# Three attentions on eight cores: PSUM split into 2 banks of scores and 4 of maxima, one maximum per key chunk for both heads, softmax per head

## The chip, the cores and the metric

The kernel runs as one program on the 8 NeuronCores of one Trainium2 chip. Each core computes 128 of the 1024 output tokens; the cores exchange nothing. The metric is device time of the slowest core in microseconds (us). Names used: TensorE (PE, with PEld for its weight loads), VectorE (DVE), ScalarE (ACT), GpSimd (POOL), SyncE (SP).

## What is computed

A transformer block followed by one more cross attention, all in width 128 with 16 heads of 8 values:

```python
def mha(q, k, v):                       # 16 heads, d = 8
    scores = jnp.einsum('bqhd,bkhd->bhqk', qh, kh) / jnp.sqrt(jnp.asarray(d, q.dtype))
    attn = jax.nn.softmax(scores, axis=-1)
    out = jnp.einsum('bhqk,bkhd->bqhd', attn, vh)
...
h = mha(q, k, v) @ self_o_w + self_o_b            # self attention over 1024 tokens ("own")
x = x + h * gate_msa
...
h = mha(q, k, v) @ cross_o_w + cross_o_b          # over 6404 context rows ("cross")
x = x + h
...
h = jax.nn.gelu(h @ mlp_w1 + mlp_b1) @ mlp_w2 + mlp_b2
x = x + h * gate_mlp
...
scores = jnp.einsum('bqhd,bkhd->bhqk', q, k) / jnp.sqrt(jnp.float32(dh))   # again over 6404 rows ("last")
attn = jax.nn.softmax(scores, axis=-1)
return x_q + (out @ Wp + bp)
```

## The kernel before, in words

Each core runs three attentions in a row: `own` (1024 keys), `cross` and `last` (6404 keys each). Heads go in 8 pairs. The first head of a pair lies on the lower 64 rows of TensorE's array, the second on the upper 64 (`rows_of(half)`), and a product takes 51 rows.

**Maxima.** The softmax needs the largest score of each query ahead of its exponentials. So all scores are computed twice. The first time, keys are the moving operand: an *event* (`event`) is one matmul of one head with one chunk of 512 keys into a bank of PSUM (L978), which VectorE reduces to one number per query (L755). Two banks (`M_BANK` 4 and 5) alternate, so TensorE may be two events ahead. For pair 0 of an attention an event is two chunks, 1024 wide, in the banks of the scores. When a pair's chunks are through, VectorE takes the maximum of the partial ones (L763), cuts it into three bf16 parts (`cut_maxima`, L774 to L781), TensorE turns them into rows (a *turn* event, L963) and VectorE copies them beside the queries (L748, L749). The second product then yields scores less their maximum.

**Batches.** A batch `g` is 4 tiles of 128 keys of a pair. `scores(g)` makes 8 matmuls, 4 tiles x 2 heads interleaved (L994), into two banks; batches alternate between banks 0, 1 and 2, 3. ScalarE's `exps(g)` reads both banks in one instruction of 1024 columns (L565). `sum_values(g)` multiplies the result by the values and adds up in bank 6 (L1010). `scores(g)` waits for `exps(g-2)`. `cross` and `last` have 13 batches to a pair and 104 in all, `own` has 2 and 16. After a pair ScalarE copies the sums out (L570).

**Order.** Each engine has its own queue, written out by hand, and takes it in order. TensorE's loop over `g` in `attend` is: at most one event, `scores(g+1)`, another event, side work, further events, `sum_values(g)`. How far events run ahead is set by `events_upto`: `OWN_AHEAD` is 5 events, `AHEAD` is 8, and in `cross` and `last` the lead grows by one event a batch over the first 8 batches (the ramp). `BEHIND` says after how many chunks of the following pair the turn of a pair stands.

**Side work.** `BESIDE` hangs other steps on batches: in `own` the keys (L919 on TensorE, then L514 and L522 on ScalarE) and values (L929, then L534) of the last six chunks of `cross`; in `cross` those of `last` with their normalisation on VectorE. GpSimd splits the keys (L465 to L469) and they travel through DRAM into the layout of the pairs. `cross` can't start before its keys have landed.

## Time and profile before

| | us |
|---|---|
| median of 3 runs | 528.4 (528.15 to 529.23) |
| the profiled execution | 526.2 |
| its span, slowest core (core 3) | 524.4 |
| busy: TensorE, VectorE, ScalarE, GpSimd | 439.1, 389.0, 304.6, 97.2 |
| chain that ended last: TensorE, VectorE, DMA, ScalarE | 56%, 28%, 6%, 4% |

The eight cores span 518.5 to 524.4 us. `own` runs from about 54 to 108 us, `cross` from 119 to 328, `last` from 345 to 519. Busy times are unions, so matmuls that run side by side count once. The chain of waits is followed back from the last instruction: at each step to what released it.

### The profile page before, as it was taken

To read this page: it belongs to the slowest core of one execution; us is meant where nothing else is said; L and a number is where in the kernel's file an instruction comes from. 1 tells how busy PE (TensorE), PEld (TensorE's weight loads), DVE (VectorE), ACT (ScalarE), POOL (GpSimd) and SP (SyncE) were. 2 spreads that over 40 slices of the span, in tenths; PEclk is the share of its full clock that TensorE was granted. 3 is DMA by queue.
4 is the path that set the end of the run, shared out by engine and by line. 5 is a ranking of instruction groups with operands and counts; after the bars stand their busy time and mean duration, and the time that the engine had idled before them with its cause. 6 is when DMAs were issued, how large, how long until landed. Compare 5 with 4: busy or idle time off the path is not lost.

```text
span 524.4 us, 11137 instructions; the slowest of 8 cores (518.5 to 524.4 us)
## 1 busy us (share of the span) xinstructions
PE 439.1 (84%) x4526; PEld 205.3 (39%) x4526; DVE 389.0 (74%) x904; ACT 304.6 (58%) x381; POOL 97.2 (19%) x119
## 2 busy tenths in 40 slices
PE   1396599838889999999999988466999999999975
PEld 1374144313333444444444443321234444444432
DVE  4956879546877989899999850358769999999910
ACT  1375167612334767686777778221337677677685
POOL 5702055421300323122222221000000000000000
PEclk9998589866755999999999999655559999999999
DMA  7839425974100618636311003993006525600000
GB/s 232 274 89 161 132 59 130 177 167 104 60 1 20 101 48 145 122 75 121 77 52 42 31 31 65 138 142 49 2 1 95 79 43 71 96 3 1 1 2 6
DMA packets 16443, 42.57 MB, mean 81 GB/s; under 512 B 3668, under 2 KB 9816, under 8 KB 14728
## 3 DMA queue, kind: packets, MB, share of 16 engines
q1 hardware_dynamic: 14984, 36.94, 35.7%
q0 software_dynamic: 1408, 4.92, 3.8%
q8 instruction: 36, 0.59, 0.5%
q14 instruction: 15, 0.12, 0.1%
HBM read 31.16 MB, written 10.69 MB: 80 GB/s over the span
## 4 chain that ended last, share of the span: by engine, by line
PE 56%; DVE 28%; DMA 6%; issue 4%; ACT 4%; SPq 1%; POOL 0%; POOLq 0%; ACTq 0%; DVEq 0%
PE ps L1010 19%; DVE max_part L755 18%; PE ps L978 16%; PE ps L994 9%; PE ps L919 5%; DMA cross_k_parts<-kp 4%; DVE xh L684 4%; PE ps L929 3%; ACT probs L565 2%; DMA x<-in_x_own 2%; PE ps L901 1%; PE ps L1021 1%; DVE max_parts L774 1%; PE ps L950 1%; DVE max_parts L781 1%
## 5 line engine op out<-in xcount | busy, mean ns | idle before, releaser
L755 DVE TENSOR_REDUCE max_part<-ps 128x1 f32<-128x512 f32 (+2 forms) x422 | 280.2, 698 | 45.3 <-PE ps L978 41.8
L565 ACT ACTIVATE probs<-ps 128x1024 f32<-128x1024 f32 (+1 forms) x224 | 224.4, 1009 | 119.2 <-PE ps L994 116.6
L978 PE MATMUL ps<-keys,cross_queries 51*128 51x512 bf16 (+1 forms) x208 | 80.0, 422 | 11.8 <-DVE max_part L755 7.4
L978 PE MATMUL ps<-keys,last_queries 51*128 51x512 bf16 (+1 forms) x208 | 83.0, 438 | 7.5 <-DVE max_part L755 6.6
L1010 PE MATMUL ps<-probs,last_values 128*17 128x256 f32 x816 | 69.4, 408 | 2.2 <-ACT probs L565 1.5
L1010 PE MATMUL ps<-probs,cross_values 128*17 128x256 f32 x816 | 69.6, 408 | 1.6 <-ACT probs L565 1.5
L994 PE MATMUL ps<-last_queries,keys 51*128 51x128 bf16 x816 | 61.4, 228 | 0.5 <-DVE last_queries L749 0.5
L994 PE MATMUL ps<-cross_queries,keys 51*128 51x128 bf16 x816 | 61.2, 228 | 0.0
L978 PEld LDWEIGHTS ps<-keys,cross_queries 51*128 51x128 bf16 x208 | 18.6, 95 | 73.2 <-DVE max_part L755 49.8
L994 PEld LDWEIGHTS ps<-last_queries,keys 51*128 51x128 bf16 x816 | 40.6, 98 | 10.1 <-issue 7.6
L994 PEld LDWEIGHTS ps<-cross_queries,keys 51*128 51x128 bf16 x816 | 40.6, 98 | 10.0 <-issue 7.3
L978 PEld LDWEIGHTS ps<-keys,last_queries 51*128 51x128 bf16 x208 | 18.7, 96 | 64.6 <-DVE max_part L755 57.5
L447 POOL TENSOR_TENSOR rstd<-mv,minus_half 128x4 f32<-128x4 f32 (+2 forms) x19 | 17.4, 917 | 126.9 <-DVE mv L675 126.9
L465 POOL TENSOR_TENSOR kr<-kf,kp 128x512 f32<-128x512 f32 (+1 forms) x19 | 21.0, 1104 | 84.2 <-ACT kp L522 84.2
L789 DVE TENSOR_REDUCE num<-ps 128x16 f32<-128x64 f32 x24 | 4.2, 215 | 42.8 <-PE ps L1021 42.8
L684 DVE TENSOR_SCALAR xh<-nat,mv,rstd 128x128 f32<-128x128 f32 (+1 forms) x59 | 34.3, 776 | 0.1
L514 ACT ACTIVATE kf<-ps,cols 128x512 f32<-128x512 f32 (+1 forms) x28 | 18.9, 674 | 17.8 <-PE ps L919 17.6
L1010 PEld LDWEIGHTS ps<-probs,last_values 128*17 128x17 f32 x816 | 14.0, 97 | 24.5 <-issue 17.1
L1010 PEld LDWEIGHTS ps<-probs,cross_values 128*17 128x17 f32 x816 | 14.2, 97 | 23.8 <-issue 14.6
L522 ACT ACTIVATE kp<-ps,cols 128x512 bf16<-128x512 f32 (+1 forms) x28 | 18.7, 668 | 5.6 <-DMA cross_k_parts<-kp 5.6
L469 POOL TENSOR_TENSOR kp<-kr,kp 128x512 bf16<-128x512 f32 (+1 forms) x19 | 21.0, 1108 | 1.5
L978 PE MATMUL ps<-keys,own_queries 51*128 51x512 bf16 x32 | 13.8, 476 | 8.3 <-issue 6.4
(124 smaller groups left out, 409.4 us busy)
## 6 DMA issues: line engine op xcount, KB each, us to landing
keys<-last_k_parts SPq DMA_DIRECT2D x48, 200.1 KB, 8.6
keys<-cross_k_parts SPq DMA_DIRECT2D x24, 200.1 KB, 6.9
cross_k_parts<-kp POOLq DMA_DIRECT2D x12, 384.0 KB, 7.8
last_k_parts<-kp SPq DMA_DIRECT2D x12, 384.0 KB, 3.7
keys<-cross_k_parts SPq DMA_DIRECT2D x24, 160.0 KB, 10.5
nat<-in_ctx SPq DMA_DIRECT2D x12, 256.0 KB, 3.0
w<-in_w SPq DMA_DIRECT2D x2, 960.0 KB, 14.4
keys<-own_k_parts SPq DMA_DIRECT2D x48, 32.0 KB, 2.8
```

The lines of the kernel that those rows point to most:

```text
L447: nc.gpsimd.tensor_tensor(rstd[:, slot, 0:tiles], mv[:, slot, 0:tiles, 1], minus_half[:, 0:tiles], ALU.pow).then_inc(sem("roots"), 1)
L465: nc.gpsimd.tensor_tensor(kr[:, i, r], kf[:, i, r], parts(0), ALU.subtract).then_inc(sem("pool_split"), 1)
L469: nc.gpsimd.tensor_tensor(parts(2), kr[:, i, r], parts(1), ALU.subtract).then_inc(split_done(c)[0], 1)
L514: nc.scalar.activation(kf[:, c.index % 2, 0:c.rows], ps[:, banks(c)[1], 0:c.rows], ACT.Identity, bias=KEYS[c.at.name][1])
L522: nc.scalar.activation(kp[:, c.index % STORES, SLOT_OF[0], 0:c.rows], ps[:, banks(c)[1], 0:c.rows], ACT.Identity, bias=KEYS[c.at.name][1]) ...
L565: nc.scalar.activation(probs[:, g % 2, :, 0:n, :].rearrange("p s t q -> p s (t q)"), src, ACT.Exp, scale=SCALE).then_inc(sem(f"{at.name}_e ...
L684: return nc.vector.tensor_scalar(target, source, mv[0:r, slot, t, 0:1], rstd[0:r, slot, t:t + 1], ALU.subtract, ALU.mult)
L755: nc.vector.tensor_reduce(max_part[:, p % 2, half, k:k + 1], src.rearrange("p b n -> p (b n)"), AX_X, ALU.max).then_inc(sem(f"{at.name}_ma ...
L919: nc.tensor.matmul(ps[:, banks(c)[1], 0:c.rows], KEYS[c.at.name][0], source(c)[:, 0:c.rows], start=True, stop=True).then_inc(sem("keyed"), 1)
L978: last = nc.tensor.matmul(ps[:, bank + k, 0:width], queries[at.name][rows_of(half), p, :], ring[n % SLOTS][rows_of(half), at.ring_at + c0: ...
L994: last = nc.tensor.matmul(ps[:, S_BANK + 2 * (g % 2) + half, n * P:(n + 1) * P], keys[rows_of(half), at.ring_at + t * P:at.ring_at + (t + ...
L1010: last = nc.tensor.matmul(ps[32 * n:32 * n + VW, O_BANK, 0:2 * P], values[at.name][:, t, p, :], probs[:, g % 2, :, n, :], start=(t < TILES ...
```

## The change

PSUM is dealt out anew: banks 0 and 1 hold scores, one for each head of a pair, and banks 2 to 5 hold products for the maxima in two groups of two. An event is now one chunk of 512 keys for both heads: two matmuls into two banks, and one VectorE reduction of 2 x 512 columns that writes two numbers. There are half as many of them. `exps(g, half)` is one ScalarE instruction of 512 columns for one head, and `scores(g, half)` waits for `exps(g-1, half)`, since the head has one bank. On TensorE one event is woven into the scores: those of head 0, the event's product of head 1, the scores of head 1, the event's product of head 0. The copy of a pair's sums now stands between the two exponentials of a batch. Leads are re-counted in double events (2 and 4, the ramp takes 4 batches), the turn stands after 1 or 3 chunks, and the last two cuts follow the third chunk. Other steps that used these banks move (`M_BANK + 2`).

```diff
--- before.py
+++ after.py
-S_BANK, M_BANK, O_BANK, X_BANK = 0, 4, 6, 7
+S_BANK, M_BANK, O_BANK, X_BANK = 0, 2, 6, 7
...
-OWN_AHEAD, AHEAD = 5, 8
+OWN_AHEAD, AHEAD = 2, 4
 PLACED = [[0], [1, 2, 3], [4, 5, 6, 7]]
-BEHIND = {"own": 3, "cross": 5, "last": 5}
+BEHIND = {"own": 1, "cross": 3, "last": 3}
+CUTS = [[0], [1], [2, 3]]
...
@@ -100,12 +101,10 @@
         self.events = []
         for p in range(PAIRS + 1):
             behind = 0 if p == 1 else BEHIND[name]
-            wide = 2 if p == 0 else 1
-            chunks = [("chunk", p, list(range(c, min(c + wide, self.chunks))), half)
-                      for c in range(0, self.chunks, wide) for half in range(2)] if p < PAIRS else []
-            turn = [("turn", p - 1, None, None)] if p else []
+            chunks = [("chunk", p, c) for c in range(self.chunks)] if p < PAIRS else []
+            turn = [("turn", p - 1, None)] if p else []
             self.events += chunks[:behind] + turn + chunks[behind:]
-        self.turn_at = [self.events.index(("turn", p, None, None)) for p in range(PAIRS)]
+        self.turn_at = [self.events.index(("turn", p, None)) for p in range(PAIRS)]
...
-        per_pair = 2 * self.chunks + 1
+        per_pair = self.chunks + 1
...
-            def exps(at, g):
-                act.wait_ge(sem(f"{at.name}_scored"), g + 1)
-                if g >= 2:
+            def exps(at, g, half):
+                act.wait_ge(sem(f"{at.name}_scored"), 2 * g + half + 1)
+                if g >= 2 and half == 0:
 
                     act.wait_ge(sem(f"{at.name}_summed"), g - 1)
                 n = len(at.batch_tiles(g))
-                src = ps[:, S_BANK + 2 * (g % 2):S_BANK + 2 * (g % 2) + 2, 0:n * P]
-                nc.scalar.activation(probs[:, g % 2, :, 0:n, :].rearrange("p s t q -> p s (t q)"), src, ACT.Exp,
-                                     scale=SCALE).then_inc(sem(f"{at.name}_exps"), 1)
+                nc.scalar.activation(probs[:, g % 2, half, 0:n, :].rearrange("p t q -> p (t q)"),
+                                     ps[:, S_BANK + half, 0:n * P], ACT.Exp, scale=SCALE
+                                     ).then_inc(sem(f"{at.name}_exps"), 1)
...
-                    exps(at, g)
+                    exps(at, g, 0)
                     if g and g % at.per_pair == 0:
                         sums_out(at, g // at.per_pair - 1)
+                    exps(at, g, 1)
...
@@ -750,17 +745,14 @@
                                           ps[HALF:HALF + PARTS, bank, 0:P // 2].bitcast(BF16)
                                           ).then_inc(sem(f"{at.name}_max_free"), 1)
                     return
-                k = chunks[0] // (2 if p == 0 else 1)
-                src = ps[:, bank:bank + n, 0:at.chunk_width(chunks[0])]
-                nc.vector.tensor_reduce(max_part[:, p % 2, half, k:k + 1], src.rearrange("p b n -> p (b n)"), AX_X, ALU.max
+                nc.vector.tensor_reduce(max_part[:, p % 2, :, c], ps[:, bank:bank + 2, 0:at.chunk_width(c)], AX_X, ALU.max
                                         ).then_inc(sem(f"{at.name}_max_free"), 1)
-                at_chunk = 2 * k + half
-                if p >= 2 and at_chunk < 4 and at is not OWN:
-                    cut_maxima(at, p - 1, at_chunk)
-                if chunks[-1] == at.chunks - 1 and half == 1:
+                if p >= 2 and c < len(CUTS) and at is not OWN:
+                    for j in CUTS[c]:
+                        cut_maxima(at, p - 1, j)
+                if c == at.chunks - 1:
                     dve.wait_ge(sem(f"{at.name}_max_free"), e + 1)
-                    nc.vector.tensor_reduce(neg_max[:, :], max_part[:, p % 2, :, 0:k + 1], AX_X, ALU.max, negate=True
+                    nc.vector.tensor_reduce(neg_max[:, :], max_part[:, p % 2, :, 0:at.chunks], AX_X, ALU.max, negate=True
                                             ).then_inc(sem(f"{at.name}_max_cut"), 1)
                     for j in range(4 if p in (0, PAIRS - 1) or at is OWN else 0):
                         cut_maxima(at, p, j)
...
@@ -951,21 +943,16 @@
                                                     start=(j == 0), stop=(j == PARTS - 1))
                     last.then_inc(sem(f"{at.name}_q_rows"), 1)
 
-            def event(at, e):
-                what, p, chunks, half = at.events[e]
-                bank, _ = at.maximum_bank(e)
+            def begin_event(at, e):
                 if e >= 2:
 
                     pe.wait_ge(sem(f"{at.name}_max_free"), e - 1)
+                what, p, c = at.events[e]
                 if what == "turn":
                     pe.wait_ge(sem(f"{at.name}_max_split"), p + 1)
-                    for s in range(2):
-                        last = nc.tensor.transpose(ps[HALF * s:HALF * s + PARTS, bank, 0:P // 2].bitcast(BF16),
-                                                   max_parts[:, p % 2, s, :], ident16[:, :])
-                    last.then_inc(sem(f"{at.name}_max_scored"), 1)
-                    return
-                n = PAIRS * at.index + p
-                if chunks[0] == 0 and half == 0:
+                elif c == 0:
+                    n = PAIRS * at.index + p
                     pe.wait_ge(sem(f"pair_loaded{n % SLOTS}"), 16 * 6 * (n // SLOTS + 1))
                     if at is CROSS and p < SLOTS:
                         pe.wait_ge(sem(f"cut_loaded{p}"), 16 * 6)
...
-                    c0, width = c * CHUNK, at.chunk_width(c)
-                    last = nc.tensor.matmul(ps[:, bank + k, 0:width], queries[at.name][rows_of(half), p, :],
-                                            ring[n % SLOTS][rows_of(half), at.ring_at + c0:at.ring_at + c0 + width],
-                                            start=True, stop=True)
-                last.then_inc(sem(f"{at.name}_max_scored"), 1)
-            def scores(at, g):
+            def half_event(at, e, half):
+                what, p, c = at.events[e]
+                bank = M_BANK + 2 * (e % 2)
+                if what == "turn":
+                    return nc.tensor.transpose(ps[HALF * half:HALF * half + PARTS, bank, 0:P // 2].bitcast(BF16),
+                                               max_parts[:, p % 2, half, :], ident16[:, :])
+                c0, width = at.ring_at + c * CHUNK, at.chunk_width(c)
+                return nc.tensor.matmul(ps[:, bank + half, 0:width], queries[at.name][rows_of(half), p, :],
+                                        ring[(PAIRS * at.index + p) % SLOTS][rows_of(half), c0:c0 + width],
+                                        start=True, stop=True)
+            def event(at, e):
+                begin_event(at, e)
+                half_event(at, e, 1)
+                half_event(at, e, 0).then_inc(sem(f"{at.name}_max_scored"), 1)
+            def scores(at, g, half):
                 p = g // at.per_pair
-                if g % at.per_pair == 0:
+                if g % at.per_pair == 0 and half == 0:
 
                     pe.wait_ge(sem(f"{at.name}_max_free"), at.turn_at[p] + 1)
-                if g >= 2:
-                    pe.wait_ge(sem(f"{at.name}_exps"), g - 1)
+                if g:
+                    pe.wait_ge(sem(f"{at.name}_exps"), 2 * (g - 1) + half + 1)
                 for n, t in enumerate(at.batch_tiles(g)):
-                    for half in range(2):
-                        last = nc.tensor.matmul(ps[:, S_BANK + 2 * (g % 2) + half, n * P:(n + 1) * P],
-                                                keys[rows_of(half), at.ring_at + t * P:at.ring_at + (t + 1) * P],
-                                                queries[at.name][rows_of(half), p, :],
-                                                start=True, stop=True)
+                    last = nc.tensor.matmul(ps[:, S_BANK + half, n * P:(n + 1) * P],
+                                            keys[rows_of(half), at.ring_at + t * P:at.ring_at + (t + 1) * P],
+                                            queries[at.name][rows_of(half), p, :], start=True, stop=True)
                 last.then_inc(sem(f"{at.name}_scored"), 1)
 
             def sum_values(at, g):
                 p = g // at.per_pair
-                pe.wait_ge(sem(f"{at.name}_exps"), g + 1)
+                pe.wait_ge(sem(f"{at.name}_exps"), 2 * g + 2)
                 if g == 0:
 
                     pe.wait_ge(sem(f"{at.name}_q_placed"), len(PLACED))
@@ -1047,13 +1042,24 @@
                             events(done + 2)
                         made = c.index + 1
                 events(at.first_events())
-                scores(at, 0)
+                for half in range(2):
+                    scores(at, 0, half)
                 finished = 0
                 for g in range(at.batches):
 
-                    events(min(done + 1, at.events_upto(g)))
+                    beside = done < at.events_upto(g) and g + 1 < at.batches and at.events[done][0] == "chunk" and (
+                        at.turn_at[(g + 1) // at.per_pair] < done)
+                    if not beside:
+                        events(min(done + 1, at.events_upto(g)))
                     if g + 1 < at.batches:
-                        scores(at, g + 1)
+                        scores(at, g + 1, 0)
+                        if beside:
+                            begin_event(at, done)
+                            half_event(at, done, 1)
+                        scores(at, g + 1, 1)
+                        if beside:
+                            half_event(at, done, 0).then_inc(sem(f"{at.name}_max_scored"), 1)
+                            done += 1
                     events(max(done, at.events_upto(g) - 1))
                     for what, c, _ in BESIDE[at.name][g]:
                         if finished and what == ("keys" if at is OWN else "turn"):
```

**TensorE in `own`,** one batch with the keys of a chunk as side work (L919) and the turn after it. Before:

```order
L978 MATMUL ps<-keys,own_queries 128x512 [waits own_max_free]
L994 MATMUL ps<-own_queries,keys 128x128 [waits own_exps]
L994 MATMUL ps<-own_queries,keys 128x128 x7
L978 MATMUL ps<-keys,own_queries 128x512 [waits own_max_free]
L919 MATMUL ps<-last_values,w 128x512 [waits values_out,ctx_t_loaded2]
L963 MATMUL ps<-ident,max_parts 3x128 [waits own_max_split,own_max_free]
```

Now (L990 are the scores, L971 the events, L911 the keys, L968 the turn):

```order
L990 MATMUL ps<-own_queries,keys 128x128 [waits own_exps]
L990 MATMUL ps<-own_queries,keys 128x128 x3
L971 MATMUL ps<-keys,own_queries 128x512 [waits own_q_placed,pair_loaded3,own_max_free]
L990 MATMUL ps<-own_queries,keys 128x128 [waits own_exps]
L990 MATMUL ps<-own_queries,keys 128x128 x3
L971 MATMUL ps<-keys,own_queries 128x512
L911 MATMUL ps<-last_values,w 128x512 [waits values_out,ctx_t_loaded2]
L968 MATMUL ps<-ident,max_parts 3x128 [waits own_max_split,own_max_free]
```

The keys still stand behind the scores of batch g+1. What those wait for has moved: the exponentials of batch g-1 before, those of batch g, head by head, now.

**ScalarE at the same place.** Before:

```order
L565 ACTIVATE probs<-ps 128x1024 [waits own_summed,own_scored]
L570 ACTIVATE sums<-ps 128x256 [waits own_summed]
L514 ACTIVATE kf<-ps,cols 128x512 [waits keys_split,keyed]
L522 ACTIVATE kp<-ps,cols 128x512 [waits cross_keys_stored2]
L565 ACTIVATE probs<-ps 128x1024 [waits own_summed,own_scored]
```

Now (L558 exponentials, L564 sums, L508 and L516 keys):

```order
L558 ACTIVATE probs<-ps 128x512 [waits own_summed,own_scored]
L564 ACTIVATE sums<-ps 128x256 [waits own_summed]
L558 ACTIVATE probs<-ps 128x512 [waits own_scored]
L508 ACTIVATE kf<-ps,cols 128x512 [waits keys_split,keyed]
L516 ACTIVATE kp<-ps,cols 128x512 [waits cross_keys_stored2]
L558 ACTIVATE probs<-ps 128x512 [waits own_summed,own_scored]
L558 ACTIVATE probs<-ps 128x512 [waits own_scored]
```

The sums moved in between the two halves of a batch; the keys stand behind both.

**TensorE in `last`, at a turn.** Before (the two events ahead of the turn are the fourth and fifth half chunks of the next pair; the cuts end after the fourth):

```order
L978 MATMUL ps<-keys,last_queries 128x512 [waits last_max_free]
L994 MATMUL ps<-last_queries,keys 128x128 [waits last_exps]
L994 MATMUL ps<-last_queries,keys 128x128 x7
L978 MATMUL ps<-keys,last_queries 128x512 [waits last_max_free]
L1010 MATMUL ps<-probs,last_values 17x256 [waits last_exps]
L1010 MATMUL ps<-probs,last_values 17x256 x3
L963 MATMUL ps<-ident,max_parts 3x128 [waits last_max_split,last_max_free]
L963 MATMUL ps<-ident,max_parts 3x128
L994 MATMUL ps<-last_queries,keys 128x128 [waits last_exps]
L994 MATMUL ps<-last_queries,keys 128x128 x5
L978 MATMUL ps<-keys,last_queries 128x512 [waits last_max_free]
```

Now (the event ahead of the turn is the third chunk, behind which two cuts stand):

```order
L971 MATMUL ps<-keys,last_queries 128x512 [waits last_max_free]
L990 MATMUL ps<-last_queries,keys 128x128 [waits last_exps]
L990 MATMUL ps<-last_queries,keys 128x128 x3
L971 MATMUL ps<-keys,last_queries 128x512
L1005 MATMUL ps<-probs,last_values 17x256 [waits last_exps]
L1005 MATMUL ps<-probs,last_values 17x256 x3
L968 MATMUL ps<-ident,max_parts 3x128 [waits last_max_split,last_max_free]
L968 MATMUL ps<-ident,max_parts 3x128
L990 MATMUL ps<-last_queries,keys 128x128 [waits last_exps]
L990 MATMUL ps<-last_queries,keys 128x128 x2
```

Between the last event ahead of the turn and the turn there is now one `sum_values`, and behind the turn no event stands beside the scores.

## Rows read from the trace of the kernel before

**Rows 1.** Stretches: busy us (instructions) of PE, PEld, DVE, ACT, POOL; clock; DMA share, GB/s.
```profile
42.00:120.00 78.00, 53.33 (x420) 26.28 (x418) 51.51 (x148) 34.81 (x56) 28.83 (x39) 0.78 0.65 137
166.00:310.00 144.00, 136.72 (x1576) 65.47 (x1573) 130.72 (x339) 105.77 (x126) 39.04 (x40) 0.99 0.37 76
390.00:500.00 110.00, 107.36 (x1403) 48.17 (x1395) 101.00 (x211) 80.31 (x85) 0.00 (x0) 0.99 0.32 47
500.00:524.40 24.40, 17.55 (x273) 6.79 (x273) 1.83 (x9) 16.23 (x19) 0.00 (x0) 0.97 0.01 4
```

**Rows 2.** Timeline of VectorE in `last`: start, length, line, what, [idle before <-releaser].
```profile
440.58 2.49 DVE L755 TENSOR_REDUCE max_part<-ps 128x1 f32<-128x512 f32 x4 [0.16 <-PE ps L978]
```

**Rows 3.** Timeline of VectorE at the start of `own`.
```profile
54.64 2.35 DVE L755 TENSOR_REDUCE max_part<-ps 128x1 f32<-128x1024 f32 x2
...
57.61 0.17 DVE L779 CAST max_parts<-max_rest 128x2 bf16<-128x2 f32 x1
57.82 0.16 DVE L781 TENSOR_TENSOR max_parts<-max_rest,max_parts 128x2 bf16<-128x2 f32 x1
58.44 0.21 DVE L748 COPY own_queries<-ps 3x128 bf16<-3x128 bf16 x1 [0.46 <-PE ps L963]
```

**Rows 4.** The chain in order of time: start, length, what.
```profile
396.08 1.90 DVE max_part L755 x3
...
485.63 1.90 DVE max_part L755 x3
```

**Rows 5.** Timeline of ScalarE: sums of pair 0 and of pair 6 in `cross`.
```profile
172.65 0.38 ACT L570 ACTIVATE sums<-ps 128x256 f32<-128x256 f32 x1
...
312.80 0.38 ACT L570 ACTIVATE sums<-ps 128x256 f32<-128x256 f32 x1
```

**Rows 6.** Timeline of the end of `last`, where no event is left.
```profile
503.84 0.40 PE L994 MATMUL ps<-last_queries,keys 51*128 51x128 bf16 x8
...
504.28 1.02 ACT L565 ACTIVATE probs<-ps 128x1024 f32<-128x1024 f32 x1 [0.16 <-PE ps L994]
...
506.72 5.17 ACT L565 ACTIVATE probs<-ps 128x1024 f32<-128x1024 f32 x5 [0.23 <-PE ps L994]
...
507.80 0.62 PE L1010 MATMUL ps<-probs,last_values 128*17 128x256 f32 x8 [0.23 <-ACT probs L565]
...
508.35 0.40 PE L994 MATMUL ps<-last_queries,keys 51*128 51x128 bf16 x8
...
508.71 0.63 PE L1010 MATMUL ps<-probs,last_values 128*17 128x256 f32 x8
```

**Rows 7.** Timeline of the very end: last sum, its copy by ScalarE.
```profile
517.89 0.62 PE L1010 MATMUL ps<-probs,last_values 128*17 128x256 f32 x6 [0.26 <-ACT probs L565]
...
518.57 0.38 ACT L570 ACTIVATE sums<-ps 128x256 f32<-128x256 f32 x1 [0.73 <-PE ps L1010]
```

**Rows 8.** Timeline of `own`: keys and values of two chunks.
```profile
72.53 0.69 ACT L514 ACTIVATE kf<-ps,cols 128x512 f32<-128x512 f32 x1 [1.15 <-PE ps L919]
...
76.94 1.13 PE L919 MATMUL ps<-last_values,w 128*128 128x512 f32 x2
...
78.11 0.69 ACT L514 ACTIVATE kf<-ps,cols 128x512 f32<-128x512 f32 x1 [1.27 <-PE ps L919]
...
79.42 1.16 PE L929 MATMUL ps<-w,last_values 128*128 128x128 f32 x8 [0.23 <-ACT kp L522]
...
80.62 0.60 ACT L534 ACTIVATE cross_values<-ps 128x512 f32<-128x512 f32 x1 [0.33 <-PE ps L929]
```

**Rows 9.** Timeline of TensorE at the start of `cross`.
```profile
119.40 1.04 PE L978 MATMUL ps<-keys,cross_queries 51*128 51x512 bf16 x4 [3.45 <-DMA keys<-cross_k_parts]
```

**Rows 10.** Timeline of the first batches of `last`: ScalarE's exponentials of batches 0 and 1, and 11; VectorE between.
```profile
365.34 1.94 ACT L565 ACTIVATE probs<-ps 128x1024 f32<-128x1024 f32 x2 [12.02 <-PE ps L994]
...
372.19 2.08 DVE L755 TENSOR_REDUCE max_part<-ps 128x1 f32<-128x512 f32 x3 [0.83 <-PE ps L978]
...
393.62 1.02 ACT L565 ACTIVATE probs<-ps 128x1024 f32<-128x1024 f32 x1 [0.76 <-PE ps L994]
```

16 lines of the change are left out of this document (6 added, 10 removed).

## The prediction, made blind

> **What bounds the kernel now.** I read the stretches first, then the timeline inside one pair, then the chain, then the two places where the stages hang together. In the steady part of `last` VectorE is busy 101 of 110 us and ScalarE 80 [rows 1]. VectorE reduces four times 512 columns in 2.49 us and then waits 0.16 us [rows 2], so a batch costs about 1.32 us there. A pair takes (485.63 - 396.08) / 5 = 17.9 us [rows 4]; in `cross`, with its side work, (312.80 - 172.65) / 6 = 23.4 us [rows 5]. At the end of `last` no event is left, and ScalarE alone sets the pace: five exponentials in 5.17 us, 1.034 us a batch [rows 6]. At the start of `cross` and `last` TensorE's clock is low and everything is slow: from exponential 0 to exponential 11 of `last` 28.3 us pass [rows 10]. `own` is another case: it is paced by the keys and values of six chunks of `cross` that go TensorE, ScalarE, TensorE, ScalarE. Two of its key steps are 78.11 - 72.53 = 5.58 us apart, and ScalarE waits 1.27 us for the second [rows 8]. `cross` starts when the last of those keys has landed: TensorE waits 3.45 us for that DMA [rows 9], so a delay of the keys passes through in full.
>
> **What the change saves.** (a) VectorE: two reductions of 512 take 1.20 to 1.24 us (four in 2.49), one of 1024 takes 1.13 to 1.18 (two in 2.35) [rows 2, 3]. That is 0.07 us a chunk, 0.8 us a pair, if VectorE stays the bound. (b) Pair 0 of `cross` and `last` was wide already; its two tail events become one: 0.8 us each, 1.6 in all. (c) The ramp. Batches of 2.9 us leave VectorE idle 0.83 us after three reductions (2.08 us) [rows 10], because two single events cover too little of TensorE's low-clock sums. Two double events are 2.27 us of VectorE, which covers them, and the ramp is 4 batches instead of 8. I take 2.4 us for these four (VectorE's 2.27 and a little), 2.0 for two more at low clock, and then five at the steady 1.45: 20.9 us to exponential 11 against 28.3. That is -7.4 us in `last`. In `cross` VectorE has side work in the same batches (its busy share over the stretch is 131 of 144 [rows 1]), and I take half, -3.5. Bounds: 0 if the clock comes back as late as before, -9 if sooner.
>
> **What it costs: the loop of the scores.** The order of both kernels shows it: before, `scores(g+1)` waited for exponentials that lay a batch back, so ScalarE always had the next batch ready. Now each head has one bank, and a batch is a closed loop between the two engines. Its terms, at the high clock: first score matmul to exponential 504.28 - 503.84 = 0.44; one 512-wide exponential 0.61 (no row has it: 256 columns of sums take 0.38 [rows 5] and 1024 take 1.034, a line through both gives 0.60; bounds 0.52, half of 1.034, and 0.69, as the key copies of 512 in rows 8); exponential's end to the next TensorE work 0.05 (506.72 + 1.03 = 507.75 to 507.80); scores to sum 508.71 - 508.35 = 0.36; sum to scores 508.35 - 507.80 = 0.55 [rows 6]. The closed path is: scores of head 0, exponential of head 0, exponential of head 1, scores of head 1 of the next batch, sum, scores of head 0 of the one after: 0.44 + 0.61 + 0.61 + 0.05 + 0.36 + 0.55 = 2.62 us for two batches, 1.31 us each. The event's two products lie beside the scores, on the other rows of the array, and cost nothing on this path.
>
> Where events are left this is the pace that VectorE set before (1.32), so (a) brings nothing. Where none are left it is 0.28 us worse than 1.034: 17 batches at the end of `last` give +4.4 us, and in `cross`, where side work fills some, +3.
>
> **What it costs: pair ends.** Three waits are new in every pair. The turn now stands one `sum_values` behind the third chunk. That chunk's reduction starts about 0.85 us after the batch began, takes 1.13, then two cuts of 0.21 each and the way to TensorE, 0.15 (57.82 to 58.44 less 0.46 idle and the cut itself is near that) [rows 3], so TensorE goes on 2.7 us after the batch began instead of 1.3: +1.4. No event stands behind the turn, so VectorE gains nothing by it. The copy of the sums stands between the two exponentials and waits for the sum, 0.68 us from its start [rows 7]: +0.9 with its own 0.38. The one batch in 13 with a second event costs +0.2, the short last batch -0.2. A pair of `last` is 13 x 1.31 + 1.4 + 0.9 = 19.3 us against 17.9, over 5.9 pairs +8. In `cross` side work adds 5.5 us a pair before, and I let it add that after; a part of the turn's wait hides under it: +7. Bounds for one pair: -0.5 (all three waits hidden) to +2.2.
>
> **What it costs: `own`.** Here the loop runs through the side work. Keys of batch g stand behind `scores(g+1)` on TensorE and behind `exps(g)` on ScalarE. Before, TensorE could issue them while ScalarE worked on `exps(g)`. Now the scores ahead of them wait for that very exponential. The loop: key matmul to ScalarE 1.17 (76.94 to 78.11), both key copies 1.26 (their end releases the values at 79.42), two exponentials 1.21, 0.05 + 0.36 for the next scores, values 1.20 (79.42 to 80.62), their copy 0.50 (0.60 long, its tail overlapped), exponential 0.61, sums 0.38, exponential 0.61, 0.05 + 0.36 [rows 5, 6, 8]: 7.8 us against 5.58. There are five such gaps; three hold a third batch or a wait of their own that swallows some of it. I take 1.6 us each: +8. Bounds +3 to +14, the upper end with the low clock in more of `own` (its mean is 0.78 now [rows 1]).
>
> **Sum.** `own` +8; `cross` -0.8 - 3.5 + 7 + 3 = +5.7; `last` -0.8 - 7.4 + 8 + 4.4 = +4.2; together +17.9 on the profiled 526.2, which is 544.1. That execution lies 2.2 us under the median of the runs shown, so the median becomes 546. The own range of this case is 532 to 560.
>
> **A rule that speaks against the change.** In the drain ScalarE's pace leaves TensorE idle a third of the time and the clock stays at 0.97 [rows 1, 6]. The Trainium skill, TensorE: Matmul & The Clock Gate, section "A second HAM failure mode: psum-queue depth-cycling", says that a kernel whose PSUM banks are cycled so that TensorE idles briefly between groups swings between the two clock levels. By the row the sum stands as it is; by the rule `cross` and `last` would hold low stretches, which is the first rival.
>
> **Rivals.**
> 1. *The clock falls in the steady parts.* With events and scores side by side, TensorE's real work per batch shrinks to about two thirds of 1.31 us. For it: `own` has 0.78. Against it: the drain is as thin and holds 2.4 GHz [rows 1]. At 1.2 GHz a batch costs about 2.0; if a sixth of the 150 steady batches and half of `own` fall, +14: 560 to 575, 567 in the middle.
> 2. *The shorter ramp wins* (the other side). The waits at turn and sums are hidden by lead that the double events give, so a pair stays at 17.9 and 23.4; the clock is back during the ramp in both stages: -8 and -8. With pair 0 -1.6, drains +5 and `own` +3, its lower bound, this is 528.4 - 10 = 518; with (a) at work as well, 508. It decides from a pair of `last` under 18.0 us and a key gap in `own` under 6.3 us.
> 3. *The two cancel.* `own` +4, pairs +0.5, ramps -8 and -4: 528 to 532, 530.
>
> **Chances.** The forecast 0.60, rival 1 0.12, rival 2 0.15, rival 3 0.13. About 0.2% is what a measurement of this kernel can tell from no change. Slower by more than that: 0.60 + 0.12 + most of rival 3, 0.80; within it 0.04; faster 0.16. The range reaches down to 522 (rival 3 and the better edge of the forecast) and up to 565 (the cheaper half of rival 1).
>
> **What would show it.** In the profile after: exponentials 512 wide of 0.60 us and, in the drain, a batch every 1.3 us in place of 1.03, with ScalarE waiting for TensorE; TensorE waiting for ScalarE ahead of the second head's scores all through; pairs of `last` near 19.3 us, of `cross` near 24.8; VectorE's share of `last` falling from 92% to some 85%; a TensorE wait of over 1 us for the cuts at every turn; key steps in `own` 7 to 8 us apart and `cross` starting 8 us later; exponential 11 of `last` some 21 us after exponential 0. A drain batch of 1.1 us, or pairs of 17.9, would prove the loop wrong.

## The result, and the profile after

The changed kernel takes 540.3 us (median of 5 runs, 533.8 to 547.4) against 528.4 before. The ratio is 1.018, with a 95% interval of 1.013 to 1.023: it is slower, by 12 us where 18 were forecast (546). The run of 547.4 us is left out of the ratio, since four of its cores ran at a lower clock (0.83 to 0.85, the others 0.87 to 0.90). The profiled execution has a span of 536.2 us on its slowest core, against 524.4.

From the page of the changed kernel (line, engine, operation, shapes, count; busy us, mean ns of one; idle time before it and what ended it):

```profile
PE 417.3 (78%) x4526; PEld 206.9 (39%) x4526; DVE 366.8 (68%) x706; ACT 324.5 (61%) x605; POOL 97.2 (18%) x119
...
L748 DVE TENSOR_REDUCE max_part<-ps 128x2 f32<-128x1024 f32 (+1 forms) x224 | 258.9, 1182 | 60.4 <-PE ps L971 58.6
L558 ACT ACTIVATE probs<-ps 128x512 f32<-128x512 f32 (+1 forms) x448 | 243.6, 589 | 87.9 <-PE ps L990 84.9
...
L990 PEld LDWEIGHTS ps<-last_queries,keys 51*128 51x128 bf16 x816 | 45.7, 97 | 61.9 <-ACT probs L558 51.1
L990 PEld LDWEIGHTS ps<-cross_queries,keys 51*128 51x128 bf16 x816 | 45.0, 97 | 61.9 <-ACT probs L558 44.0
...
L968 PE MATMUL ps<-ident,max_parts 128*3 128x128 bf16 x48 | 5.6, 228 | 27.8 <-DVE max_parts L773 27.8
```

The single score bank stands in two rows: TensorE's scores wait 44 to 51 us a stage for the exponentials. The turn stands in the last: the turns (48 transposes in 24 turns) wait 27.8 us for the cuts of the maxima.

Stretches of the changed kernel, the six pairs of `last` on its slowest core and then the six of `cross` on core 4 (columns as in rows 1):

```profile
399.54:514.26 114.72, 100.39 (x1397) 46.32 (x1395) 92.03 (x126) 86.33 (x162) 0.00 (x0) 0.97 0.29 42
```
```profile
172.80:314.70 141.90, 126.21 (x1532) 62.78 (x1530) 117.35 (x249) 109.89 (x201) 39.37 (x40) 0.99 0.36 74
```

VectorE, busy for 92% of the steady part of `last` before [rows 1], is busy for 92.0 of 114.7 us now, 80%. What bounds it now are the waits between the engines. ("Six pairs" is, here and below, the time from the copy of the sums of pair 0 to that of pair 6.)

Where the time went, stage by stage. The marks are places that every core's trace has (first event of a stage, exponential 0 and 11, copies of the sums). Each mark is taken as the median of its times on the eight cores of the profiled execution, and a figure is the difference of two marks. A figure so made can lie up to 1 us off the median of the cores' own stretches (for `cross`, exponential 11 to the sums of pair 6, that one is 144.3 before and 151.9 after). The stretches that hardly changed are left out; the median spans are 522.0 and 530.8 us, 8.8 apart:

| stretch | before | after | change | forecast |
|---|---|---|---|---|
| start to exponential 0 of `own` | 60.6 | 58.8 | -1.8 | none |
| to the first event of `cross` | 55.5 | 65.3 | +9.8 | +8 |
| to exponential 0 of `cross` | 21.9 | 23.1 | +1.2 | -0.8 |
| to exponential 11 | 27.4 | 17.9 | -9.5 | -3.5 |
| to the sums of pair 6 | 144.9 | 151.6 | +6.6 | +7 |
| last pair of `cross` | 14.6 | 18.0 | +3.4 | +3 |
| first event of `last` to exponential 0 | 19.9 | 18.1 | -1.8 | -0.8 |
| to exponential 11 | 27.9 | 19.3 | -8.6 | -7.4 |
| to the sums of pair 6 | 111.7 | 118.5 | +6.8 | +8 |
| last pair of `last` | 13.4 | 16.05 | +2.7 | +4.4 |

The costs came nearly as forecast (29.3 us where 30.4 were), and the gains were larger: 18.1 us in the two ramps where 10.9 were forecast. That the costs fit so well is in part luck, as the paragraph on the clock shows.

**The loop of the scores.** ScalarE in the middle of a pair of `last`, and then both engines in the last pair, in the changed kernel (start, length, engine, line, what, [idle before <-releaser]):

```profile
460.46 2.21 ACT L558 ACTIVATE probs<-ps 128x512 f32<-128x512 f32 x4 [0.88 <-PE ps L990]
462.92 2.21 ACT L558 ACTIVATE probs<-ps 128x512 f32<-128x512 f32 x4 [0.25 <-PE ps L990]
465.38 2.21 ACT L558 ACTIVATE probs<-ps 128x512 f32<-128x512 f32 x4 [0.25 <-PE ps L990]
...
516.51 2.17 ACT L558 ACTIVATE probs<-ps 128x512 f32<-128x512 f32 x4 [0.28 <-PE ps L990]
...
517.64 0.22 PEld L990 LDWEIGHTS ps<-last_queries,keys 51*128 51x128 bf16 x4 [0.27 <-ACT probs L558]
...
518.52 0.42 PEld L990 LDWEIGHTS ps<-last_queries,keys 51*128 51x128 bf16 x8 [0.42 <-ACT probs L558]
...
518.96 1.08 ACT L558 ACTIVATE probs<-ps 128x512 f32<-128x512 f32 x2 [0.29 <-PE ps L990]
```

The loop is there, and as forecast it closes over two batches: four exponentials, then a wait for TensorE's scores. Its length is (465.38 - 460.46) / 2 = 2.46 us in the steady part and 518.96 - 516.51 = 2.45 in the last pair, so 1.23 us a batch and not 1.31. The term that was too large is the pair of exponentials: I had put 0.61 + 0.61, and the two take 1.08, since one begins 0.1 us before the other ends. The Trainium skill, ScalarE: Activation LUTs, says that back-to-back activations overlap by about 93 ns (part "What ACT_TABLE_LOAD costs"); the trace agrees.

**The turn.** The same stretch of the changed kernel's trace, all engines, at a turn:

```profile
470.30 1.09 ACT L558 ACTIVATE probs<-ps 128x512 f32<-128x512 f32 x2 [0.24 <-PE ps L990]
...
470.65 1.22 DVE L748 TENSOR_REDUCE max_part<-ps 128x2 f32<-128x1024 f32 x1
471.79 0.16 DVE L771 CAST max_parts<-max_rest 128x2 bf16<-128x2 f32 x1
471.98 0.17 DVE L773 TENSOR_TENSOR max_parts<-max_rest,max_parts 128x2 bf16<-128x2 f32 x1
...
472.29 0.22 PE L968 MATMUL ps<-ident,max_parts 128*3 128x128 bf16 x2 [1.23 <-DVE max_parts L773]
...
472.82 0.87 ACT L558 ACTIVATE probs<-ps 128x384 f32<-128x384 f32 x2 [1.44 <-PE ps L990]
...
474.75 0.38 ACT L564 ACTIVATE sums<-ps 128x256 f32<-128x256 f32 x1 [0.29 <-PE ps L1005]
```

The two last cuts stand behind the third chunk's reduction, TensorE waits 1.23 us for them with the next scores behind the turn, and from one batch's exponentials to the next 472.82 - 470.30 = 2.52 us pass where 1.23 are usual: +1.3, forecast +1.4. The copy of the sums waits 0.29 us and lasts 0.38, between two exponentials.

**The clock.** Before, the six pairs ran at a mean granted clock of 1.00 on seven of the eight cores in `cross` and on all eight in `last`. After, no core has 1.00 in either: 0.95 to 0.99 in `cross`, 0.94 to 0.99 in `last`. Core 0 needs 145.2 us for the pairs of `cross` and core 4, at 0.99, needs 141.9 (shown above). Core 0's row:

```profile
171.40:316.60 145.20, 129.93 (x1532) 64.41 (x1528) 117.80 (x249) 109.81 (x201) 39.36 (x40) 0.95 0.33 72
```

A mean of 0.95 is a stretch at 1.2 GHz in a part that held 2.4 before. What the change costs without it can be read as well: the version of experiment 5 has the changed kernel's instructions in all these pairs, and two of its cores hold a clock of 1.00 through those of `cross`, two through those of `last`. The kernel before, core 3:

```profile
172.65:312.80 140.15, 133.03 (x1537) 63.99 (x1534) 125.14 (x323) 103.55 (x125) 39.28 (x40) 1.00 0.37 76
397.23:505.20 107.97, 104.88 (x1400) 46.96 (x1396) 95.92 (x200) 79.50 (x86) 0.00 (x0) 1.00 0.30 44
```

The version of experiment 5, `cross` on core 0, then `last` on core 3:

```profile
167.71:308.35 140.64, 124.85 (x1537) 61.94 (x1536) 117.77 (x249) 109.94 (x202) 39.36 (x40) 1.00 0.37 75
```
```profile
387.50:500.42 112.92, 98.26 (x1401) 45.97 (x1400) 92.01 (x126) 86.34 (x163) 0.00 (x0) 1.00 0.29 43
```

At full clock the six pairs cost 0.5 us more in `cross` and 4.9 us more in `last`. The rest of what the changed kernel's cores lose there, 3.9 us in `cross` and 1.0 in `last` (medians of the cores' own stretches), comes with the clock. This is the effect of the first rival, at a small size. The Trainium skill's section "A second HAM failure mode: psum-queue depth-cycling" (TensorE: Matmul & The Clock Gate) describes such swings for kernels that cycle through their PSUM banks, and this trace agrees with it in kind, with 145.2 us at 0.95 against 140.6 at 1.00 for the same instructions. That the single banks bring the swings about is not shown: versions with double-buffered score banks have them on some cores too (0.94 in `cross` on core 5 of experiment 4, 0.95 on core 3 of experiment 11).

### The profile page after: what moved, and what is told of

Read it like the earlier page. It is cut to its first block, busy times and chain, and to the rows that moved or that the text cites. A ratio compares the mean times of both kernels' runs of the same rounds, so it can differ in the third digit from the quotient of the medians.

```text
span 536.2 us, 11163 instructions; the slowest of 8 cores (528.6 to 536.2 us)
## 1 busy us (share of the span) xinstructions
PE 417.3 (78%) x4526; PEld 206.9 (39%) x4526; DVE 366.8 (68%) x706; ACT 324.5 (61%) x605; POOL 97.2 (18%) x119
## 4 chain that ended last, share of the span: by engine, by line
PE 45%; DVE 28%; ACT 16%; issue 6%; DMA 4%; SPq 0%; POOL 0%; POOLq 0%; ACTq 0%; DVEq 0%
DVE max_part L748 18%; PE ps L990 14%; ACT probs L558 13%; PE ps L1005 12%; PE ps L971 5%; PE ps L911 5%; PE ps L921 4%; DVE xh L679 4%; DMA cross_k_parts<-kp 2%; ACT kp L516 2%; DMA x<-in_x_own 2%; PE ps L893 1%; PE ps L1016 1%; PE ps L942 1%; DVE stats L657 1%
## 5 line engine op out<-in xcount | busy, mean ns | idle before, releaser
L748 DVE TENSOR_REDUCE max_part<-ps 128x2 f32<-128x1024 f32 (+1 forms) x224 | 258.9, 1182 | 60.4 <-PE ps L971 58.6
L558 ACT ACTIVATE probs<-ps 128x512 f32<-128x512 f32 (+1 forms) x448 | 243.6, 589 | 87.9 <-PE ps L990 84.9
L990 PE MATMUL ps<-last_queries,keys 51*128 51x128 bf16 x816 | 73.0, 226 | 7.9 <-ACT probs L558 5.2
L990 PE MATMUL ps<-cross_queries,keys 51*128 51x128 bf16 x816 | 71.8, 224 | 8.4 <-ACT probs L558 4.8
L971 PE MATMUL ps<-keys,last_queries 51*128 51x512 bf16 (+1 forms) x208 | 66.6, 425 | 7.5 <-DVE max_part L748 7.0
L990 PEld LDWEIGHTS ps<-last_queries,keys 51*128 51x128 bf16 x816 | 45.7, 97 | 61.9 <-ACT probs L558 51.1
L990 PEld LDWEIGHTS ps<-cross_queries,keys 51*128 51x128 bf16 x816 | 45.0, 97 | 61.9 <-ACT probs L558 44.0
L971 PE MATMUL ps<-keys,cross_queries 51*128 51x512 bf16 (+1 forms) x208 | 64.8, 411 | 4.4 <-DVE max_part L748 3.5
L508 ACT ACTIVATE kf<-ps,cols 128x512 f32<-128x512 f32 (+1 forms) x28 | 18.8, 672 | 24.0 <-PE ps L911 23.9
L968 PE MATMUL ps<-ident,max_parts 128*3 128x128 bf16 x48 | 5.6, 228 | 27.8 <-DVE max_parts L773 27.8
L516 ACT ACTIVATE kp<-ps,cols 128x512 bf16<-128x512 f32 (+1 forms) x28 | 18.8, 671 | 7.8 <-DMA cross_k_parts<-kp 7.8
L971 PEld LDWEIGHTS ps<-keys,last_queries 51*128 51x128 bf16 x208 | 17.8, 95 | 14.4 <-DVE max_part L748 13.5
L990 PE MATMUL ps<-own_queries,keys 51*128 51x128 bf16 x128 | 13.9, 251 | 11.5 <-ACT probs L558 10.9
L971 PEld LDWEIGHTS ps<-keys,cross_queries 51*128 51x128 bf16 x208 | 17.4, 94 | 12.6 <-DVE max_part L748 10.9
L463 POOL TENSOR_TENSOR kp<-kr,kp 128x512 bf16<-128x512 f32 (+1 forms) x19 | 21.1, 1109 | 1.5
## 6 DMA issues: line engine op xcount, KB each, us to landing
keys<-cross_k_parts SPq DMA_DIRECT2D x24, 160.0 KB, 10.9
```

The lines of the kernel that those rows point to most:

```text
L463: nc.gpsimd.tensor_tensor(parts(2), kr[:, i, r], parts(1), ALU.subtract).then_inc(split_done(c)[0], 1)
L508: nc.scalar.activation(kf[:, c.index % 2, 0:c.rows], ps[:, banks(c)[1], 0:c.rows], ACT.Identity, bias=KEYS[c.at.name][1])
L516: nc.scalar.activation(kp[:, c.index % STORES, SLOT_OF[0], 0:c.rows], ps[:, banks(c)[1], 0:c.rows], ACT.Identity, bias=KEYS[c.at.name][1]) ...
L558: nc.scalar.activation(probs[:, g % 2, half, 0:n, :].rearrange("p t q -> p (t q)"), ps[:, S_BANK + half, 0:n * P], ACT.Exp, scale=SCALE).t ...
L748: nc.vector.tensor_reduce(max_part[:, p % 2, :, c], ps[:, bank:bank + 2, 0:at.chunk_width(c)], AX_X, ALU.max).then_inc(sem(f"{at.name}_max ...
L971: return nc.tensor.matmul(ps[:, bank + half, 0:width], queries[at.name][rows_of(half), p, :], ring[(PAIRS * at.index + p) % SLOTS][rows_of ...
```

## The experiments

All ran against the kernel before, with its own runs beside them (528.3 to 529.9 us median). "The changed kernel" is the one of 540.3 us.

**1. The turn's wait taken away (from the changed kernel).**

```
-CUTS = [[0], [1], [2, 3]]
+CUTS = [[0, 1], [2, 3]]
```

> The changed kernel (540.3 us), with all four cuts of the maxima put ahead of the third chunk's reduction (two behind the first chunk's, two behind the second's), so that the turn no longer waits for that reduction. Theory: at the turn one batch of `last` takes 2.52 us in place of 1.23, 1.3 us in each of six pairs of `last` and about 0.5 in each of `cross`, and VectorE has room for it; then pairs of `last` come from 18.8 to about 17.5 us, those of `cross` to about 23.0, and the time is 540.3 - 7.8 - 3 = 529 to 530 us. Rival: VectorE's own work sets the pair (about 16.5 us of work in `last`, plus what it loses in the loop) and the wait only moves to another place: pairs of `last` stay above 18.4 us and the time stays above 537 us.

Measured: 524.5 us, ratio 0.988 (0.984 to 0.991). The edit changes no work, only where two instructions of 0.16 us stand. At a turn on its slowest core:

```profile
458.44 1.08 ACT L558 ACTIVATE probs<-ps 128x512 f32<-128x512 f32 x2 [0.24 <-PE ps L990]
...
458.81 0.16 DVE L771 CAST max_parts<-max_rest 128x2 bf16<-128x2 f32 x1
459.00 0.17 DVE L773 TENSOR_TENSOR max_parts<-max_rest,max_parts 128x2 bf16<-128x2 f32 x1
459.08 1.22 DVE L748 TENSOR_REDUCE max_part<-ps 128x2 f32<-128x1024 f32 x1
459.31 0.22 PE L968 MATMUL ps<-ident,max_parts 128*3 128x128 bf16 x2
...
459.84 0.87 ACT L558 ACTIVATE probs<-ps 128x384 f32<-128x384 f32 x2 [0.32 <-PE ps L990]
```

The cuts stand ahead of the reduction, the turn has no wait, and the batch takes 459.84 - 458.44 = 1.40 us in place of 2.52. The six pairs of `last` come from 113.9 to 110.0 us and the six of `cross` from 144.3 to 138.9 (medians), but the clock is not the same in both. On core 5 of this run it is 1.00 in both stages, `cross` and `last`:

```profile
168.88:306.79 137.91, 124.86 (x1532) 62.13 (x1529) 118.63 (x249) 109.93 (x201) 39.27 (x40) 1.00 0.37 78
384.62:492.91 108.29, 98.45 (x1397) 46.23 (x1394) 91.52 (x126) 86.39 (x162) 0.00 (x0) 1.00 0.30 44
```

Against 140.64 and 112.92 us at the same clock (paragraph on the clock above) the edit takes off 2.7 us in `cross`, where the theory had 3, and 4.6 in `last`, where it had 7.8: the turn wins 1.12 us, but the batch behind it takes 1.30 us where it took 1.05, and the step into the last pair wins nothing. So the wait was a cost, and in `cross` it costs much less than 1.3 us a pair, as the theory had it; the rest of the 5.4 us there came with the clock. Another 2.1 us lie ahead of the first copy of the sums in `cross`. The time is 4.5 us under the theory's range, and the rival, with a time above 537 us, is out.

**2. The side work of `own` ahead of the scores (from the changed kernel).**

```
 for g in range(at.batches):
+    if at is OWN:
+        side_work(g)
     ...
         scores(at, g + 1, 0)
     ...
-    for what, c, _ in BESIDE[at.name][g]:
...
+    if at is not OWN:
+        side_work(g)
```

`side_work(g)` holds the loop over the finish, keys and values of a batch, unchanged.

> The changed kernel (540.3 us), with the keys, values and finishes of `own` issued on TensorE ahead of the next batch's scores, where they don't wait for the exponentials. Theory: the 9.3 us that the six key steps of `own` lose come from the scores that stand ahead of the side work and wait for an exponential; then key steps are 5.5 to 6.5 us apart in place of 7 to 10.7, `cross` starts 8 to 9 us earlier, and the time is 531 to 533 us. Rival: the steps are long because TensorE's clock is low in most of `own` and ScalarE's copies and exponentials fill it; then the gaps stay above 7.5 us and the time above 537 us.

Measured: 528.1 us, ratio 0.995 (0.991 to 0.999). ScalarE on core 4 in `own`, first the changed kernel, then this one:

```profile
69.80 0.69 ACT L508 ACTIVATE kf<-ps,cols 128x512 f32<-128x512 f32 x1 [1.55 <-PE ps L911]
...
73.62 0.60 ACT L528 ACTIVATE cross_values<-ps 128x512 f32<-128x512 f32 x1 [1.58 <-PE ps L921]
...
77.02 0.69 ACT L508 ACTIVATE kf<-ps,cols 128x512 f32<-128x512 f32 x1 [1.55 <-PE ps L911]
```
```profile
65.79 0.69 ACT L508 ACTIVATE kf<-ps,cols 128x512 f32<-128x512 f32 x1 [0.15 <-PE ps L911]
...
68.44 0.60 ACT L528 ACTIVATE cross_values<-ps 128x512 f32<-128x512 f32 x1 [0.42 <-PE ps L921]
...
70.62 0.69 ACT L508 ACTIVATE kf<-ps,cols 128x512 f32<-128x512 f32 x1 [0.16 <-PE ps L911]
```

ScalarE waited 1.58 us for the values and 1.55 for the keys; with the side work ahead of the scores it waits 0.42 and 0.16, and the step takes 4.83 us in place of 7.22 (5.58 before the change, [rows 8]). The first event of `cross` comes 11 us sooner on the median core. The low clock was not the cause. The theory's 8 to 9 us were too few by about 2, and the time is 3 us under its range.

**3. The short ramp alone (from the kernel before).**

```
-        ahead = min(self.extra, g + 1) if self.ramp else self.extra
+        ahead = min(self.extra, 2 * (g + 1)) if self.ramp else self.extra
```

> The kernel before (528.4 us), with its eight extra events taken two to a batch at the start of `cross` and `last` (four batches in place of eight); events stay single, banks and exponentials as before. Theory: the shorter ramp itself is what brings the changed kernel its 9.6 us in `cross` and 8.2 us in `last`; then from exponential 0 to exponential 11 pass about 20 us in both (27.5 and 28.3 before), and the time is 528.4 - 12 to - 16, 512 to 516 us. Rival: the gain needs one maximum for two products, since single events leave VectorE idle at the low clock; then both stretches stay above 25 us and the time is 524 to 529 us.

Measured: 522.0 us, ratio 0.984 (0.981 to 0.988). Exponential 0 to 11 takes 23.5 us in `cross` and 23.9 in `last` (27.4 and 27.9): nearly half of the changed kernel's gain, so each theory had a part. One line makes the kernel before 1.6% faster.

**4. Two exponentials from double-buffered banks (from the kernel before).**

```
-    nc.scalar.activation(probs[:, g % 2, :, 0:n, :]..., src (both banks), ACT.Exp, scale=SCALE)...
+    for half in range(2):
+        last = nc.scalar.activation(probs[:, g % 2, half, 0:n, :]...,
+                                    ps[:, S_BANK + 2 * (g % 2) + half, 0:n * P], ACT.Exp, scale=SCALE)
+    last.then_inc(sem(f"{at.name}_exps"), 1)
```

> The kernel before (528.4 us), with each exponential of 1024 columns taken as two of 512, one a head, from the same two pairs of banks: ScalarE's split without the closed loop. Theory: ScalarE's own split costs little (two of 0.60 us that overlap by about 0.1, 1.09 in place of 1.034), so that a batch in the drain takes 1.09 us and the time is 529 to 531 us; the 1.23 us of a drain batch in the changed kernel then come from the single banks. Rival: the split alone makes the batch 1.2 us; then the drain takes 2.7 us more a stage, and the time is 533 to 535 us.

Measured: 530.3 us, ratio 1.002 (1.000 to 1.005). ScalarE in the last pair on core 0:

```profile
504.22 11.49 ACT L565 ACTIVATE probs<-ps 128x512 f32<-128x512 f32 x22 [0.16 <-PE ps L995]
```

11.49 / 22 = 0.522 us an exponential, 1.045 a batch, against 1.034 for one of 1024 columns [rows 6]. In the drain the split costs next to nothing: the last pair of `last` takes 13.75 us in place of 13.4. But ScalarE alone did not set the pace there, as the prediction had read from five exponentials in 5.17 us. Two rows of the kernel before, of the second and third of those five:

```profile
507.64 1.02 ACT L565 ACTIVATE probs<-ps 128x1024 f32<-128x1024 f32 x1
...
508.79 1.02 ACT L565 ACTIVATE probs<-ps 128x1024 f32<-128x1024 f32 x1
```

The first of the five begins at 506.72 [rows 6], so the steps are 0.92 us, where an exponential begins 0.1 us before the one ahead of it ends, and 1.15 us, with 0.13 us of idle time, too short for the view to print. The 1.034 is their mean. For ScalarE itself two exponentials of 512 columns, 1.04 us, cost 0.12 us more than one of 1024 without a wait; that idle time takes it up.

**5. The loop opened where no event is left (from the changed kernel).**

```
+    def scores_at(self, g):
+        k = g - (PAIRS - 1) * self.per_pair
+        return S_BANK + (2 * ((k + 1) % 2) if k >= 0 else 0), g - (2 if k >= 0 else 1)
...
-                    pe.wait_ge(sem(f"{at.name}_exps"), 2 * (g - 1) + half + 1)
+                    pe.wait_ge(sem(f"{at.name}_exps"), 2 * user + half + 1)
```

> The changed kernel (540.3 us), with two of the maxima's banks given to the scores in the last pair of each stage, where no event is left: scores of a batch then wait for exponentials two batches back. Exponentials stay 512 wide. Theory: the 1.23 us of a drain batch are the closed loop of the single banks; with it open the batch takes 1.06 to 1.09 us, as ScalarE's two overlapping exponentials in the kernel before, and the last part of `last` (copy of sums 6 to the last) comes from 16.05 to about 14 us, that of `cross` from 18.0 to about 15.5: time 535 to 537 us. Rival: TensorE or ScalarE itself sets 1.23 us in this order; then both parts stay and the time is 539 to 541 us.

Measured: 530.9 us, ratio 1.004 (1.001 to 1.007). ScalarE in the last pair of `last` on core 3:

```profile
500.42 0.38 ACT L568 ACTIVATE sums<-ps 128x256 f32<-128x256 f32 x1
500.70 13.08 ACT L562 ACTIVATE probs<-ps 128x512 f32<-128x512 f32 x25
514.51 0.38 ACT L568 ACTIVATE sums<-ps 128x256 f32<-128x256 f32 x1 [0.73 <-PE ps L1010]
```

25 exponentials without a wait, 0.523 us each, 1.05 a batch where the closed loop has 1.23. That part takes 14.1 us (16.05), the one of `cross` 15.5 (18.0). The gain is larger than expected, since `own` has a last pair too: from its last key copy to its last sums 5.4 us in place of 9.55. About 1.6 of these 4.2 us go again into the wait between those sums and the first event of `cross` (12.8 us, 11.2 in the changed kernel). With experiment 4 this settles it for the last pairs: the single bank is the cost, not the width of the exponentials.

**6. The edits of experiments 1 and 2 together** (the two diffs above).

> The changed kernel with both edits: the four cuts ahead of the third chunk's reduction, and the side work of `own` ahead of the next scores. Theory: the two costs lie in different stages and add up (each alone took 12.0 us off the median span of the cores), so the median span is 530.8 - 24 = 507 us and the time 514 to 517 us, a ratio of about 0.975 to the kernel before. Rival: part of the gain of either comes from the clock or from DMAs that the other moves; then the time stays above 519 us.

Measured: 510.7 us, ratio 0.967 (0.961 to 0.972), median span 505.6. They add up, and a little more; the time is 3 us under the expected range.

**7. As experiment 6, and the copy of the sums behind both exponentials.**

```
                     exps(at, g, 0)
+                    exps(at, g, 1)
                     if g and g % at.per_pair == 0:
                         sums_out(at, g // at.per_pair - 1)
-                    exps(at, g, 1)
```

> As the run before this one, and the copy of the sums put behind the second head's exponential in place of between the two. Theory: the copy waits 0.3 us and takes 0.38 between two exponentials, and that batch takes 1.64 us in place of 1.23; behind both it still holds the first sums of the pair, so a pair wins 0.1 to 0.3 us and the whole 2 to 5 us: 510 to 514 us. Rival: the next pair's first sums now start after the copy, later than before, and TensorE, whose scores stand behind them, hands the delay on: no change or up to 4 us slower than the run before this one.

Measured: 507.2 us, ratio 0.959 (0.954 to 0.964). Six pairs of `cross` take 135.2 us in place of 138.9 and six of `last` 106.6 in place of 108.9. Compared at the same clock it is 3.5 us in both: in `cross` 137.9 to 134.4 at 1.00, in `last` 110.0 to 106.5 at 0.97. That is 0.6 us a pair, more than expected.

**8. The edits of experiments 1, 2, 5 and 7 together.**

> All four edits together: cuts ahead of the third chunk's reduction, side work of `own` ahead of the scores, copy of the sums behind both exponentials, open loop in the last pair. Theory: they add up, 4 to 6 us under the run with the first three, 506 to 509 us, a ratio to the kernel before of 0.96. Rival: the last pair gains nothing, and it stands where that run does.

Measured: 501.3 us, ratio 0.947 (0.942 to 0.952), below the expected range because experiment 7 was; the 5.9 us that the open loop brings lie inside its 4 to 6. Of them 4.0 lie in the two last pairs, and 1.7 in the other pairs of `last`, where five of the eight cores hold a clock of 1.00 and all had 0.97 in experiment 7. This version beats both kernels, the one before by 5.3%.

**9. The long ramp in the changed kernel.**

```
-        ahead = min(self.extra, g + 1) if self.ramp else self.extra
+        ahead = min(self.extra, (g + 2) // 2) if self.ramp else self.extra
```

> The changed kernel (540.3 us), with its four extra events at the start of `cross` and `last` taken one to every second batch, so that the ramp is eight batches again, as before the change. From exponential 0 to exponential 11 passed 27.5 us before the change (medians of the cores), 23.5 us with the short ramp and single events, and 17.9 (`cross`) and 19.3 us (`last`) in the changed kernel. Theory: the second part, 4 to 5.5 us, comes from what TensorE does beside in the double events (the two products beside the scores, on the other rows of the array) and not from the length; then the long ramp costs here what it cost there, 4 us a stage: 21 to 24 us, and the time is 546 to 549 us. Rival 1: it is all the double form; 18 to 20 us and 540 us. Rival 2: it is all the length, which acts only where it is short in time: 26 us or more, 555 us.

Measured: 536.3 us, ratio 1.016 (1.010 to 1.022). Exponential 0 to 11 takes 17.1 us in `cross` and 19.7 in `last`, as with the short ramp (17.9 and 19.3). My theory of that run fell and its first rival held: with double events the length of the ramp is worth nothing. I had put the whole 6 to 9 us above the changed kernel. Its median lies 4 us under it, which is no difference that can be told: the ratios are 1.016 (1.010 to 1.022) and 1.018 (1.013 to 1.023). The six pairs of `cross` take 141.2 us instead of 144.3, because six of the eight cores held a clock of 1.00 through them (140.6 us each), where none of the changed kernel's did. That is not to be put down to the ramp either: in experiments 2 and 5, whose pairs of `cross` have the changed kernel's instructions and whose ramp is the short one, two cores each hold 1.00 and others 0.95. What brings the clock down no run shows.

What the double form does stands in the rows of the ramp of `last`. First the changed kernel, at 1.2 GHz (its clock is 0.50 up to 387.0 us and 0.92 over the next 3):

```profile
380.50 0.64 PE L971 MATMUL ps<-keys,last_queries 51*128 51x512 bf16 x2
...
380.78 4.75 DVE L748 TENSOR_REDUCE max_part<-ps 128x2 f32<-128x1024 f32 x4 [0.43 <-PE ps L971]
...
385.84 6.63 DVE L748 TENSOR_REDUCE max_part<-ps 128x2 f32<-128x1024 f32 x6 [0.30 <-PE ps L971]
```

Then the kernel before:

```profile
372.61 1.02 ACT L565 ACTIVATE probs<-ps 128x1024 f32<-128x1024 f32 x1 [1.88 <-PE ps L994]
...
372.94 0.61 PE L978 MATMUL ps<-keys,last_queries 51*128 51x512 bf16 x1 [0.35 <-DVE max_part L755]
...
375.54 1.02 ACT L565 ACTIVATE probs<-ps 128x1024 f32<-128x1024 f32 x1 [1.90 <-PE ps L994]
```

Before, a batch took 375.54 - 372.61 = 2.93 us and held three single maxima, one product at a time, and VectorE waited 0.83 of it [rows 10]. After, two products of the two heads lie beside each other: both in 0.64 us, where one alone took 0.61. Four double reductions go through in 385.84 - 380.78 = 5.06 us, with the wait of 0.30 behind them: 0.63 us for each maximum over 512 columns, where it was 2.93 / 3 = 0.98. The Trainium skill, TensorEngine Tiling (Array Packing), section "Key Properties", says that tiles of the array work independently, so that matrix products on different rows may run in parallel; the 0.64 us for two agree.

Over exponential 0 to 11 the whole reads so on core 3, first the kernel before (`last`, `cross`), then the changed one (`last`, `cross`):

```profile
365.30:393.60 28.30, 25.88 (x203) 9.38 (x203) 19.14 (x34) 11.15 (x11) 0.00 (x0) 0.51 0.00 1
141.00:168.50 27.50, 24.99 (x202) 9.22 (x201) 21.18 (x49) 11.12 (x12) 1.02 (x1) 0.51 0.04 15
```
```profile
375.00:395.10 20.10, 18.26 (x200) 7.96 (x200) 17.09 (x17) 11.98 (x23) 0.00 (x0) 0.69 0.01 2
152.70:170.60 17.90, 16.44 (x193) 7.57 (x194) 16.98 (x29) 12.26 (x22) 1.02 (x1) 0.83 0.00 1
```

VectorE's idle time falls from 9.2 to 3.0 us in `last` and from 6.3 to 0.9 in `cross`, and its own work by 2.1 and 4.2 us. With so little idle time left VectorE bounds the stretch, and the length of the ramp has nothing left to give. The clock comes back sooner as well (means 0.51 to 0.69 and 0.83); its share of the gain no run separates.

**10. The best version with two double events a batch in its ramp.**

```
+        ahead = min(self.extra, 2 * (g + 1)) if self.ramp else self.extra
```

> The version with all four edits (501.3 us), with its four extra double events taken two to a batch. Theory: TensorE's low clock makes the ramp's batches long and VectorE would now have three double reductions (3.4 us) in each of two batches, as much as the batches they replace: from exponential 0 to exponential 11 it stays at 17.5 to 20 us and the time at 500 to 503 us. Rival: fewer batches at the low clock bring the clock back sooner, 1 to 2 us a stage, 497 to 499 us.

Measured: 502.7 us, ratio 0.950 (0.946 to 0.954), no different from 501.3. Exponential 0 to 11 takes 18.4 us in `cross` and 21.1 in `last`, where the best version has 17.5 and 19.6. The other side of experiment 9: a shorter ramp gains nothing either, since VectorE had next to no idle time left.

**11. The short ramp and the moved side work, in the kernel before.** The edits of experiments 3 and 2, on the kernel before.

> The kernel before with the short ramp (522.0 us), and the side work of `own` ahead of the next scores. Theory: in that kernel the scores ahead of the side work wait for exponentials two batches back, which are long done, so the place of the side work costs nothing and moving it brings nothing: 521 to 523 us, the last key copy of `own` 37 us after exponential 0 as before. Rival: side work ahead of the scores shortens the chain of keys in this kernel too, and the last key copy comes 3 us or more sooner: 517 to 519 us.

Measured: 525.4 us, ratio 0.993 (0.990 to 0.997), 3.4 us slower than the short ramp alone. Both sides missed: the place of the side work is not free there, and ahead of the scores is the worse one. On core 4 the same stretch, exponential 0 of `own` to its last key copy, first in this kernel and then in that of experiment 3:

```profile
60.40:101.70 41.30, 32.80 (x293) 17.07 (x295) 28.21 (x95) 23.66 (x34) 18.52 (x20) 0.87 0.60 116
```
```profile
61.50:98.50 37.00, 32.70 (x302) 15.92 (x301) 30.90 (x94) 23.19 (x35) 18.34 (x20) 0.92 0.50 99
```

4.3 us more, at a lower clock. With two pairs of score banks the scores could go out while ScalarE was busy, and the side work ahead of them, which waits for ScalarE's copies, now holds them back. That is argued and not shown; how much is the clock's stays open.

## Why the prediction came out as it did

- **(a) VectorE's wide reduction brings nothing where events are left**: held in the changed kernel, where VectorE waits 58.6 us for TensorE. With most of the waits gone (experiment 8) a pair of `last` takes 104.9 / 6 = 17.5 us at a clock of 1.00, against 108.0 / 6 = 18.0 before: 0.5 us of the 0.8 that it was to be worth with VectorE as the bound.
- **(b) Pair 0**: -1.8 us in `last` (forecast -0.8), but +1.2 in `cross`, where the forecast had the wrong sign. No run separates this.
- **(c) The ramp, the first step that failed.** In `last` its size was nearly right (-8.6, forecast -7.4), in `cross` it was mis-sized by 6 us (-9.5, forecast -3.5), and its reason was wrong in part: I put it down to four batches instead of eight. The length is worth 4 us a stage in the old form (experiment 3) and nothing in the new (experiments 9 and 10). I had halved the gain of `cross` because VectorE has side work there, without asking how much of that work the idle 0.83 us a batch could take up, or what pairing saves of VectorE's own work: 4.2 us there (experiment 9). The clock also came back sooner: over the ramp of `cross` its mean is 0.83 on core 3 and was 0.51.
- **The loop of the scores**: mechanism and path right, one term 0.14 us too large, so 1.23 us a batch and not 1.31. In the last pairs that gives +2.7 in `last` (forecast +4.4, which counted 17 batches where 13 lie in the last pair, and 17 x 0.28 is 4.8 and not 4.4) and +3.4 in `cross` (+3). Experiments 4 and 5 show it. The 1.034 us of the old drain were read as ScalarE's own pace, which is 0.92 (experiment 4); as the pace of the drain they stand.
- **Pair ends, the second step that failed.** The places were right, the sizes were not. The wait at the turn holds its batch up by 1.3 us (forecast +1.4; the terms given for it, 0.85 + 1.13 + 0.42 + 0.15, make 2.55 and not 2.7), but taking it away wins 0.8 us a pair in `last` and 0.5 in `cross`; the copy of the sums costs 0.6 a pair (forecast +0.9). Pairs of `last` take 114.7 / 6 = 19.1 us on the slowest core and 19.0 on the median one (forecast 19.3), and 18.8 at full clock. Pairs of `cross` take 144.3 / 6 = 24.0 (forecast 24.8) and at full clock 23.4, as before the change: the waits cost nearly nothing there, which fits that the side work hides them; no run takes the side work away to show it. For `cross` the sum of the table fits (+6.6, forecast +7) by luck: at full clock 3.4 us lie between exponential 11 and the first copy of the sums, where the turn of pair 1 waits (experiment 1 takes back 2.1 of them), and only 0.5 in the pairs; the clock made up the rest.
- **`own`**: +9.8 (-1.8 ahead of it), forecast +8. On core 4, whose clock is high, a key step takes 7.22 us (forecast 7.8 without the discount) against 5.58. But the cause of the late `cross` was in part another: its first event waits for its queries and not for the keys' DMA, as [rows 9] had before. On the slowest core:

```profile
129.47 0.61 PE L971 MATMUL ps<-keys,cross_queries 51*128 51x512 bf16 x2 [0.56 <-ACT cross_queries L548]
```

  So it does on all eight cores, where before all eight waited for the keys' DMA, 2.2 to 6.6 us. The closed loop of the last pair of `own`, 4.2 us by the marks of the cores, had not been in the sum. The wait for the keys took about 2.4 us of it up: from the last sums of `own` to the first event of `cross` pass 11.2 us where 13.6 did.
- **The clock**: the forecast held it at 2.4 GHz in the steady parts. It falls on all cores for some time (0.95 to 0.99 in `cross`), at a cost of 3.9 us there and 1.0 in `last` on the median core. So a piece of the first rival came on top, and it stood in for what the pair ends cost less than forecast: at full clock they, with the stretch ahead of the first sums, cost 9.8 us in the two stages where 15 were forecast.
- **Rival 2** (the shorter ramp wins) had its gain right and its condition too: it did not decide because pairs of `last` stayed at 19 us and key steps above 6.3. With both mended (experiment 6) the same kernel takes 510.7 us.

On the median core the change costs 8.8 us, 9.1 less than the sum's 17.9: -6.0 and -1.2 from the two ramps, -1.6 from the pairs, -1.3 from the two last pairs, -1.0 from the start of `last`, +2.0 from the start of `cross`. The time is that of the slowest core, and it lost 11.8 us, since its clock was lower in `own`: a mean of 0.80 from exponential 0 to the last key copy, 48.1 us long, where core 4 has 0.95 and 44.6. So 5.7 us were left by which the forecast was too high, a miss of 9 less one of 3 in the other direction. The -1.6 from the pairs is itself the difference of the two errors above, pair ends too dear and the clock left out.

## What to carry to other kernels

Giving banks from one side of a double buffer to the other turns every wait that was a batch old into one that is current: work out the closed loop over all its instructions, and then see what stands behind the waiting engine, because that (side work, a turn, a copy) is what pays. Most of this change's loss was not the banks but places left as they were: moving two cuts of 0.16 us ahead of a reduction took 12 us off the median span, some of them with the clock, and issuing the keys ahead of the scores as much. Where a stretch gets shorter, take out the length and the form one at a time before you name the cause. Where the clock differs between cores, compare cores at the same clock: here it turned a cost of 6.6 us that seemed to confirm the forecast into one of 3.9.

## What the runs showed of the hardware that was not expected

- Two products on different rows of the array took 0.64 us together at 1.2 GHz and one alone 0.61: with the pairing that the change brought VectorE waited 0.30 us in 5.06 at that clock, where it had waited 0.83 us in each batch of 2.93.
- Eight cores with the same program show different clocks in the same stage (0.95 to 0.99 in `cross`), and so spans from 528.6 to 536.2 us. The same instructions take 140.6 us on every core that holds a clock of 1.00 and 145.2 to 145.5 at 0.95, whichever experiment it is.
- Two exponentials of 1024 columns in a row began 0.92 us apart though each took 1.02 us.
